# Attention layers of a graph network on one core: chunks of 3, 6, 6, 6 and 4 tiles in place of 3, 4, 6, 6 and 6

## What was changed

The chunks of an attention layer are cut as 3, 6, 6, 6 and 4 tiles. The number of chunks, the widest chunk and the first chunk stay. Nothing else is edited.

```diff
-GCHUNK = [3, 4, 6, 6, 6]
+GCHUNK = [3, 6, 6, 6, 4]
 GWIDE = max(GCHUNK) * 125
 GC = len(GCHUNK)
 GSTART = [sum(GCHUNK[:c]) for c in range(GC)]
```

## What the kernel has to compute

```python
def _gat_conv(x, src, dst, W, a_src, a_dst, b, n_nodes):
    h = x @ W
    alpha_s = h @ a_src
    alpha_d = h @ a_dst
    e = alpha_s[src] + alpha_d[dst]
    e = jnp.where(e > 0, e, NEG_SLOPE * e)
    m = jax.ops.segment_max(e, dst, num_segments=n_nodes)
    m = jnp.where(jnp.isfinite(m), m, 0.0)
    ex = jnp.exp(e - m[dst])
    s = jax.ops.segment_sum(ex, dst, num_segments=n_nodes)
    alpha = ex / (s[dst] + 1e-16)
    out = jax.ops.segment_sum(alpha[:, None] * h[src], dst, num_segments=n_nodes)
    return out + b
h = _gat_conv(x, src, dst, W1, a1s, a1d, b1, n)
h = jax.nn.relu(h)
h = _gat_conv(h, src, dst, W2, a2s, a2d, b2, n)
h = jax.nn.relu(h)
return _gat_conv(h, src, dst, W3, a3s, a3d, b3, n)
```

## The kernel as it stood

| engine | busy us | share of the span |
|---|---|---|
| TensorE matmul | 1783.5 | 75% |
| VectorE | 1667.6 | 70% |
| ScalarE | 1237.7 | 52% |
| GpSimd | 1124.7 | 47% |

### Profiler output for the unedited kernel

One profiled execution on the slowest core, in us unless ns is written; L12 is line 12 of the kernel. 1 busy time (PEld: TensorE's weight loads), 2 busy tenths in 40 slices (PEclk: granted clock), 3 DMA queues, 4 the chain that ended last, 5 costly groups with the idle time before them and its releaser, 6 DMA issues. The chain is left out here.

```text
span 2374.8 us, 34792 instructions
## 1 busy us (share of the span) xinstructions
PE 1783.5 (75%) x8596; PEld 861.0 (36%) x8597; DVE 1667.6 (70%) x4201; ACT 1237.7 (52%) x2384; POOL 1124.7 (47%) x1008
## 2 busy tenths in 40 slices
PE   2777776825788878887888784678967896788676
PEld 0222223512344444443444444324332333233344
DVE  9999994353566655665666553899779977998554
ACT  5777773122333333333333330489948994799411
POOL 3000000026666666666666651368836884688500
PEclk9999998967888988898889885799979997999877
DMA  1000001011111111111111112000000000000000
GB/s 64 0 0 0 0 0 67 1 51 27 35 29 28 29 33 29 29 29 32 29 29 30 32 17 100 2 1 1 0 1 1 1 0 1 1 1 0 14 1 14
DMA packets 28833, 44.91 MB, mean 19 GB/s; under 512 B 12401, under 2 KB 13407, under 8 KB 28635
## 3 DMA queue, kind: packets, MB, share of 16 engines
q0 software_dynamic: 17664, 18.12, 4.4%
q1 hardware_dynamic: 11096, 25.89, 2.9%
HBM read 36.58 MB, written 7.39 MB: 19 GB/s over the span
## 5 line engine op out<-in xcount | busy, mean ns | idle before, releaser
L761 POOL DMA_INDIRECT adj<-h_table,l_idx x544 | 563.1, 1035 | 321.8 <-issue 149.5
L951 DVE TENSOR_SCALAR adj<-adj,node_key 125x1024 f16<-125x1024 f16 x825 | 379.5, 502 | 361.7 <-remote 154.3
L1495 POOL TENSOR_TENSOR gat_ring<-gat_ring,adj 125x750 f32<-125x750 f32 (+2 forms) x375 | 502.8, 1341 | 214.8 <-ACT gat_ring L1551 211.2
L896 PE MATMUL psum<-adj,x_sb 125*128 125x512 f16 x1650 | 445.9, 418 | 34.6 <-DVE adj L951 28.7
L824 ACT ACTIVATE l_z<-psum 128x320 f32<-128x320 f32 x204 | 89.3, 438 | 567.2 <-remote 225.1
L1389 DVE SCALAR_TENSOR_TENSOR gat_ring<-x_sb,gat_node,psum 125x750 f32<-125x750 f32 (+2 forms) x375 | 318.8, 858 | 52.4 <-PE psum L1627 41.7
L1549 ACT ACTIVATE gat_ring<-gat_ring,gat_node 125x750 f32<-125x750 f32 (+2 forms) x375 | 304.2, 811 | 63.2 <-DVE gat_ring L1389 59.6
L1624 PE MATMUL psum<-gat_ring,gat_hx 125*65 125x500 f32 (+1 forms) x500 | 257.3, 608 | 67.8 <-POOL gat_ring L1495 67.1
L364 PE MATMUL psum<-col_hot,src_hot 128*128 128x500 bf16 x808 | 206.1, 377 | 97.1 <-DVE src_hot L293 76.5
L1551 ACT ACTIVATE gat_ring<-gat_ring 125x750 f32<-125x750 f32 (+2 forms) x375 | 271.8, 725 | 11.9
L1358 DVE SCALAR_TENSOR_TENSOR psum<-adj,gat_node,psum 125x750 f32<-125x750 f16 (+1 forms) x276 | 257.0, 931 | 1.3
(11 more groups left out here) (243 smaller groups left out, 2037.9 us busy)
## 6 DMA issues: line engine op xcount, KB each, us to landing
adj<-h_table,l_idx POOLq DMA_INDIRECT x544
adj<-key_table SPq DMA_DIRECT2D x33, 250.0 KB
adj_saved<-adj SPq DMA_DIRECT2D x1, 3840.3 KB
adj<-adj_saved SPq DMA_DIRECT2D x5, 768.1 KB
x_saved<-x_sb SPq DMA_DIRECT2D x2, 781.2 KB
x_sb<-x_saved SPq DMA_DIRECT2D x2, 781.2 KB
x_sb<-in_x SPq DMA_DIRECT2D x1, 781.2 KB
out<-x_sb SPq DMA_DIRECT2D x5, 156.2 KB
```

The lines of the kernel that those rows point to most:

```text
L761: pool.indirect_dma_start(out=to[:, t, :], out_offset=None, in_=table[:, :], in_offset=bass.IndirectOffsetOnAxis(ap=index[:, t:t + 1], axi ...
L896: last = pe.matmul(psum[:, 3 + t, :], h_parts[:, k, :], select[0:P, k % SELECTS, t * GE:(t + 1) * GE], start=(k == 0), stop=(k == NT - 1), ...
L951: v.tensor_scalar(select[0:P, k % SELECTS, :], keys, node_key[:, k:k + 1], None, ALU.is_equal).then_inc(s_sel, 1)
L1495: pool.tensor_tensor(slot, slot, adj[:, k, cols(c)], ALU.mult).then_inc(s["weight_ready"], 1)
```

## Expected

VectorE was taken to bound chunks with next-chunk maxima beside their exponents, ScalarE's Relu and Exp the last chunk. Terms of +6, +6.5, -2, -2.7 and -11 gave -3.2 us a layer, -9.5 for three: 2364 us, range 2355 to 2373.

## Measured

Run time stayed within half a per cent, down by 0.46%.

The kernel after the change takes 2362.39 us (median of nine runs, 2358.55 to 2373.75), against 2373.18 us for nine runs of the kernel before (2370.02 to 2382.46). The ratio is 0.9954, with a 95% interval of 0.9936 to 0.9973: 6 to 15 us less. The profiled execution took 2359.44 us, its span is 2357.7 us.

A forecast was written before the change was run, and what follows sets the result against it.

The forecast's parts named there:

- chunk 0, maxima of six tiles in place of four: First chunk: 25 maxima at 0.26 us more each, less half a microsecond of VectorE idle time, +6 us a layer.
- chunk 1, exponents of six tiles in place of four: Second chunk: becomes a 6/6 stage of 48.5 us where 4/6 takes 42.0, +6.5 us a layer.
- chunk 2, its last maxima narrower: Third chunk: ends with eight maxima of four tiles, 0.26 us less each, about -2 us a layer.
- chunk 3, falls to ScalarE's pace: Fourth chunk: VectorE has less to do than ScalarE, so 46.7 us falls to about 44, -2.7 us a layer.
- chunk 4, and the way to the next layer: Last chunk: 25 four-tile steps 0.41 us shorter each, plus about 1 us behind them, -11 us a layer.
- The mechanism: Attention layers: VectorE sets the pace while next-chunk maxima remain, ScalarE in the last chunk; work only changes order.
- Relu and Exp up to 1.74 us: Last chunk: ScalarE's step takes 1.74 us for six tiles against 1.33 us for four.
- the relief in chunks 2 and 3: Third and fourth chunks: narrower last maxima give about -2 us, then ScalarE's pace gives -2.7 us a layer.
- a shorter drain, projection and absorption: Behind the last chunk's steps: these get shorter with four tiles, about 1 us a layer.
- three layers as three times one: All attention layers: -3.2 us for a layer gives -9.5 us for three.
- The strongest objection: Last chunk: GpSimd or five slots hold steps at 1.5 us, not 1.33; +1 us a layer, 2376 us; no separate chance.

## Afterwards

### Why the prediction came out as it did

An attention layer goes through its destinations in five chunks. In each chunk VectorE makes 25 exponents of the chunk's width and, beside them, the 25 maxima that the next chunk needs; ScalarE applies Relu and Exp to each exponent, GpSimd multiplies it, TensorE adds it up. A chunk's time runs from the copy of its own row on ScalarE to that of the next chunk, the last chunk's (the last stage) to the copy of its sums.

The main cause of the measured 0.5% is the last chunk. It has no maxima beside it, ScalarE's Relu and Exp set its step, and with four tiles in place of six the step is 1.26 us in place of 1.67: in the second layer the last stage went from 48.20 to 36.62 us. With the old order kept and two tiles left out of the last chunk on every engine, the kernel took 24 to 40 us less; with the narrow chunk put in the middle, where VectorE sets the pace, it took 1.0012 times the time before (0.9998 to 1.0026), so nothing was gained.

The 11.6 us of the last stage are more than paid for in chunks 0 and 1, which take 12.6 us longer; a layer gains only because chunks 2 and 3 give back 4.5 us. Over chunks 0 to 3 the price is 8.0 us. VectorE's busy time there grows by 6.6 us (169.8 to 176.4), about what 25 exponents cost by taking six tiles in place of four: they leave the last chunk, where VectorE has time to spare, while the maxima only change places among chunks 0 to 3. The other 1.4 us are idle time of VectorE: 2.7 us more of it in chunks 2 and 3, as chunk 3 now goes by ScalarE's pace, and 1.3 us less in chunks 0 and 1.

Point by point, for the second layer:

| term | predicted, us | measured, us |
|---|---|---|
| chunk 0, maxima of six tiles in place of four | +6 | +6.00 |
| chunk 1, exponents of six tiles in place of four | +6.5 | +6.55 |
| chunk 2, its last maxima narrower | -2 | -1.06 |
| chunk 3, falls to ScalarE's pace | -2.7 | -3.47 |
| chunk 4, and the way to the next layer | -11 | -11.58 and +0.34 |
| a layer | -3.2 | -3.22 |

The mechanism was as forecast, but that the second layer's sum agrees to 0.02 us is luck: errors of up to 0.9 us in the terms cancel. The forecast added Relu and Exp up to 1.74 us for a step of six tiles and 1.33 us for one of four; from Relu to Relu they took 1.67 and 1.26 us, as a Relu starts 0.10 us before the Exp ahead of it ends, and only the difference came out as forecast. Chunk 0's +6 was put down to 25 wider maxima, less half a microsecond of idle time. The trace has 24 maxima of chunk 1 in that stretch where it had 23, VectorE busy for 6.7 us more and idle for 0.7 us less. Three steps of the forecast were off.

The first is the relief in chunks 2 and 3, which was cut at the wrong place: VectorE runs further ahead at the end of chunk 2 and does 27 maxima in that stretch where it did 26, so a part of the relief is booked in chunk 3; together they gave 4.5 us where 4.7 was forecast.

The second: the forecast counted a shorter drain, projection and absorption behind the last chunk, about 1 us. The drain did shrink (ScalarE's wait for the last product fell from 3.27 to 2.29 us, inside the last stage), but the way to the next layer grew by 0.34 us.

```profile
1961.77 0.58 ACT L1506 ACTIVATE gat_hT<-psum 65x500 f32<-65x500 f32 x1 [2.29 <-PE psum L1624]
```

The trace shows why. Between VectorE's extremes of the scores and the next layer's maxima stands an all-reduce on GpSimd, and it does not start until 5.7 to 5.9 us after GpSimd's last multiplication. Before, the projection took so long that this was nearly hidden: VectorE's extremes (L1313) were ready 0.16 us before the all-reduce started, and VectorE then waited 0.55 us for it:

```profile
1978.46 0.18 DVE L1313 TENSOR_REDUCE gat_ext<-gat_node 125x1 f32<-125x25 f32 x1
...
1978.80 0.37 POOL L1488 PARTITION_ALL_REDUCE gat_ext<-gat_ext  x1 [5.83 <-DVE gat_ext L1313]
...
1979.28 0.16 DVE L1316 TENSOR_TENSOR gat_ext<-gat_ext 125x1 f32<-125x1 f32 x1 [0.55 <-POOL gat_ext L1488]
```

After the change VectorE has its extremes ready sooner behind the last multiplication, 1.29 us before the all-reduce starts, and waits 1.69 us:

```profile
1964.90 0.18 DVE L1313 TENSOR_REDUCE gat_ext<-gat_node 125x1 f32<-125x25 f32 x1
...
1966.37 0.37 POOL L1488 PARTITION_ALL_REDUCE gat_ext<-gat_ext  x1 [5.75 <-issue]
...
1966.85 0.16 DVE L1316 TENSOR_TENSOR gat_ext<-gat_ext 125x1 f32<-125x1 f32 x1 [1.69 <-POOL gat_ext L1488]
```

From the all-reduce's start to the next layer's first row copy it is 19.61 us in both. So what projection and absorption saved was given back at a gate that hardly moved. That the gate hangs on GpSimd's last multiplication is read from six traces, those of before and after and of four variants of the kernel: ahead of the second and third layer the all-reduce started 5.73 to 5.89 us after it in every one, while VectorE's extremes had been ready for anything from 0.13 to 1.43 us. It was not tried by taking it away.

The third: the forecast took 9.5 us for three layers as three times one. The traces give 7.4 us: the third layer gave 3.5 us without its end, the second 3.2, the first only 0.7. After the change, in the first layer, chunks 1, 2 and 3 took 0.6 to 0.8 us longer than the same chunks of the second, with a mean granted clock of TensorE of 0.95 to 0.96 there, against 0.96, 1.00 and 1.00. The kernel before has such stages in its first layer too, and lost less to them (its last stage 48.75 us at 0.96, against 48.20 at 1.00). Chunk 1 lost 0.8 us at about the same clock, so the clock does not account for all of it. One trace of each kernel does not show whether this part belongs to the change; the cause stays open.

The median fell by 10.8 us, and 7.4 us of that are seen in the attention layers of the two traces. Both lie in the interval of 6 to 15 us, and the part of the program ahead of the attention, which is not edited, moved by 11 us between six executions. So it is partly luck that the median of 2362.39 us lies within 2 us of the forecast 2364: the attention layers gave 2.1 us less than forecast in the traces, and where the other 3.4 us of the median come from is not shown.

The strongest objection was that GpSimd, or the way round the five buffer slots that the engines share, would hold four-tile steps at 1.5 us. They took 1.26 us. With two tiles left out of the last chunk on all engines but ScalarE, the step stayed at 1.68 us; with them left out on ScalarE alone, it fell to about 1.54 us, GpSimd's own pace. So the objection had the next limit right, and it went away only because the narrow chunk makes GpSimd lighter as well (1.07 us for a multiplication in place of 1.51).

The step that carried the most, 0.41 us less per step for two tiles less, agrees with the Trainium skill, "ScalarE: Activation LUTs", section "What ACT_TABLE_LOAD costs", which has an activation at 0.833 ns for each element of a partition whatever the function. By that page two activations of 250 columns less are an estimated 0.42 us; the trace has 1.67 less 1.26.

### What to carry to other kernels

When a pipeline over several engines has interleaved work ahead (here the next chunk's maxima), its last stage lacks that work and may have another limit than the rest, as here. A narrow piece there gains what that limit saves, 11.6 us in this case; the price is the width that it pushes into the stages of the usual limit, here 8.0 us, so the gain is a small difference. Sum each engine's busy time stage by stage before moving sizes; where one engine fills each of the stages that pay, as here, the forecast is sums of durations. And look at what follows the last stage: where, as here, a gate runs from one engine's last instruction, shortening the work beside it gives nothing back.

### What the runs showed of the hardware

The all-reduce on GpSimd began 5.73 to 5.89 us after the last multiplication on that engine, in six traces, ahead of the second and the third layer, whether the wait's last releaser was VectorE or, as the profile has it, "issue" (no wait that the profile shows). The line's instructions show a configuration change right after the multiplications (after the change the last stands at 1960.8 us, with the multiplication over at 1960.63 us, and the all-reduce starts 5.6 us later):

```profile
L1488 POOLq MODIFY_POOL_CONFIG  x6: 11/11/16, 1473.2 to 1960.8; - x6
L1488 POOL PARTITION_ALL_REDUCE gat_ext<-gat_ext x3: 372/372/373, 1479.3 to 1966.4; - x3
```

The Trainium skill, "GPSIMD Engine Reference", section "2.1 Instruction dispatch", has about 6 us for the first call to a freshly loaded kernel after such an instruction, with nothing to see in the profile. The 5.6 us here agree with it in size, and a gap of this size stands ahead of both later layers in all six traces. Multiplications stand between one all-reduce and the next; that they are the reason why it comes back was not tried.

With two tiles left out of ScalarE's part of the last chunk alone, GpSimd's multiplications of six tiles ran one behind the other at 1.54 us a step. With ScalarE's full part the timeline had shown 1.51 us and 0.16 us of idle time: all but 0.03 us of that gap was a wait, and not a cost of the engine.
